# Moving the normalisation and block transpose of y, for one sequence in four, into the following slot

**Trace summary.** How to read it: one execution, slowest core, us unless ns; L and a number is a source line. 1 busy time by engine, 2 the same in 40 slices (tenths; PEclk the granted TensorE clock), 3 DMA queues, 4 the chain that set the end, 5 groups by cost and what they waited for, 6 DMA issues and landing times.

```text
span 566.4 us, 12117 instructions
## 1 busy us (share of the span) xinstructions
PE 520.5 (92%) x4267; PEld 403.8 (71%) x4267; DVE 398.0 (70%) x888; ACT 363.6 (64%) x1382; POOL 155.3 (27%) x149
## 2 busy tenths in 40 slices
PE   1999999989999999999999999999999999997576
PEld 1577676767777777777777787777787777775454
DVE  4756667677887777677778877677776666665393
ACT  1806575567765777777775767577777766677340
POOL 3131011032323222333324322222333222211145
PEclk9999999999999999999999999999999999998689
DMA  8643454144555655566555656465555444354113
GB/s 250 249 149 113 131 206 168 57 133 153 163 187 180 199 185 185 169 189 204 189 186 169 197 189 198 163 206 185 168 170 184 154 150 149 114 161 137 58 54 111
DMA packets 75923, 92.96 MB, mean 164 GB/s; under 512 B 8456, under 2 KB 48968, under 8 KB 75864
## 3 DMA queue, kind: packets, MB, share of 16 engines
q1 hardware_dynamic: 75592, 92.09, 49.4%
q0 software_dynamic: 160, 0.07, 0.0%
q10 hardware_dynamic: 112, 0.03, 0.0%
HBM read 54.89 MB, written 37.27 MB: 163 GB/s over the span
## 4 chain that ended last, share of the span: by engine, by line
PE 61%; ACT 18%; DVE 13%; POOL 3%; issue 3%; DMA 1%; ACTq 0%; DVEq 0%; POOLq 0%
PE bank_b L332 21%; PE bank_a L332 21%; ACT score L630 6%; ACT probs L630 6%; PE score L391 4%; PE bank_t L409 4%; PE bank_y L434 4%; PE bank_y L441 2%; DVE stats L909 2%; DVE y L901 2%; POOL rstd L747 1%; DVE y L922 1%; DMA yT<-in_mask_BxS_ff_dram 1%; ACT q_T L601 1%; DVE late L939 1%
## 5 line engine op out<-in xcount | busy, mean ns | idle before, releaser
L752 POOL TENSOR_TENSOR v<-v,mask_tab 128x512 f32<-128x512 f32 x32 | 33.4, 1045 | 238.8 <-DVE v L870 238.8
L659 ACT ACTIVATE hT_hi<-late 128x512 fp32r<-128x512 f32 x30 | 19.0, 632 | 115.1 <-DVE late L939 115.1
L630 ACT ACTIVATE probs<-score,neg_max 128x128 f32<-128x128 f32 x256 | 91.5, 440 | 0.0
L890 DVE COPY probsT<-bank_t 128x512 f32<-128x512 f32 x31 | 21.4, 691 | 95.8 <-PE bank_t L409 95.8
L630 ACT ACTIVATE score<-score,neg_max 128x128 f32<-128x128 f32 x248 | 85.6, 354 | 1.1
L876 DVE TENSOR_REDUCE neg_max<-score 128x4 f32<-128x512 f32 x128 | 79.2, 677 | 3.7 <-PE score L400 3.7
L630 ACT ACTIVATION_READ_ACCUMULATOR probs<-score,neg_max 128x1 f32 x256 | 72.1, 282 | 0.0
L747 POOL TENSOR_TENSOR rstd<-var,minus_half 128x1 f32<-128x1 f32 (+1 forms) x37 | 24.9, 679 | 115.2 <-DVE var L917 67.5
L332 PE MATMUL bank_a<-wo_hi,hT_hi 128*128 128x512 f32 x108 | 49.1, 454 | 6.5 <-POOL hT_lo L783 6.5
L630 ACT ACTIVATION_READ_ACCUMULATOR score<-score,neg_max 128x1 f32 x248 | 54.9, 221 | 0.0
L332 PE MATMUL bank_a<-zT_hi,wq_hi 128*128 128x512 f32 x128 | 53.2, 416 | 0.4 <-DVE res L944 0.4
(11 more groups left out here) (181 smaller groups left out, 1253.9 us busy)
## 6 DMA issues: line engine op xcount, KB each, us to landing
p_dram<-p_blocks SPq DMA_DIRECT2D x31, 512.0 KB, 3.8
p_turns<-p_dram SPq DMA_DIRECT2D x124, 128.0 KB, 2.6
late<-z_dram SPq DMA_DIRECT2D x152, 64.0 KB, 2.1
z<-in_x_dram SPq DMA_DIRECT2D x32, 256.0 KB, 3.1
res<-in_x_dram SPq DMA_DIRECT2D x32, 256.0 KB, 3.2
out_dram<-res SPq DMA_DIRECT2D x32, 256.0 KB, 2.0
z_dram<-late SPq DMA_DIRECT2D x28, 256.0 KB, 2.0
z_dram<-z_blocks SPq DMA_DIRECT2D x20, 256.0 KB, 2.3
```

The source lines that it names most:

```text
L630: last = act_fn(into[:, cols], score[h][:, cols], ACT.Exp, bias=neg_max[:, s % 2, c:c + 1], accum_out=exp_sum[:, s % 2, c:c + 1])
L752: nc.gpsimd.tensor_tensor(mine, mine, mask_tab[:, m:m + 1].broadcast_to([P, D]), ALU.mult).then_inc(v_masked, 1)
L890: V.tensor_copy(probsT[2], bank_t[:, :]).then_inc(pair_kept, 1)
```

**Timings so far.**

| what | value |
|---|---|
| profiled execution, time and span | 568.22 us, 566.4 us |
| busy PE, DVE, ACT, POOL | 92%, 70%, 64%, 27% |
| mean granted TensorE clock | 0.985 |
| chain that ended last, by engine | PE 61%, ACT 18%, DVE 13%, POOL 3% |
| of it DVE y L922, POOL rstd L747 | 1%, 1% |
| VectorE, normalise y (L922), mean of 32 | 540 ns |
| VectorE, block transpose of y (L928), mean of 28 | 712 ns |

**Reference program.**

```python
xn = layer_norm(x, norm_w, norm_b)                 # x: 32 sequences x 128 tokens x 512
q, k = xn @ q_w + q_b, xn @ k_w + k_b              # 16 heads of 32
att = softmax(einsum('bnhl,bmhl->bnmh', q, k) + (1 - mask) * -1e6, axis=2)
v = (xn @ v_w + v_b) * src_mask
y = einsum('bnmh,bmhl->bnhl', att, v)
e = silu(cond) @ emb_w + emb_b
scale, shift = split(e, 2)
h = layer_norm(y, sb_norm_w, sb_norm_b) * (1 + scale) + shift
out = x + silu(h) @ out_w + out_b
```

**Modification.** For n divisible by four (n = 0, 4, ... 24), `normalise_y(n)` and `block_z2(n)` go from slot n + 4 to slot n + 5, behind the four maxima and `split_moved_z` and ahead of the first `block_probs`. In SyncE's queue `put_z2(n)` goes from the end of slot n + 4 to slot n + 5, behind the loads and ahead of `put_probs`, and `move_z2(n)` from the beginning of slot n + 5 to right behind that put. The other sequences, and the last group, stay as they were.

```diff
@@ -291,7 +291,7 @@
             for s in range(SEQS + 3):
                 if within(s - 1) and s - 1 < LAST:
                     move_probs(s - 1)
-                if 0 <= s - 5 < SEQS - GB:
+                if 0 <= s - 5 < SEQS - GB and (s - 5) % GB:
                     move_z2(s - 5)
                 if ZD <= s + 6 < SEQS:
                     move_z(s + 6)
@@ -308,11 +308,14 @@
                     load_mask_parts(s // KT + 1)
                 if GB <= s - 3 < SEQS:
                     load_res(s - 3)
+                if 0 <= s - 5 < SEQS - GB and (s - 5) % GB == 0:
+                    put_z2(s - 5)
+                    move_z2(s - 5)
                 if s < LAST:
                     put_probs(s)
                 if s - 6 >= 0:
                     store(s - 6)
-                if 0 <= s - 4 < SEQS - GB:
+                if 0 <= s - 4 < SEQS - GB and (s - 4) % GB:
                     put_z2(s - 4)
                 if ZD <= s + 7 < SEQS:
                     put_z(s + 7)
@@ -1043,6 +1046,10 @@
                     split_z(s + 5, bank_y)
                 elif within(s + 5):
                     split_moved_z(s + 5)
+                if 0 <= s - 5 < SEQS - GB and (s - 5) % GB == 0:
+
+                    normalise_y(s - 5)
+                    block_z2(s - 5)
                 if s < LAST:
                     block_probs(s, 0)
                 if s + 6 < ZD:
@@ -1068,10 +1075,12 @@
                     split_w("o")
                 if within(s - 6):
                     add_out(s - 6, bank_a)
-                if within(s - 4):
+                if 0 <= s - 4 < SEQS - GB:
+                    if (s - 4) % GB:
+                        normalise_y(s - 4)
+                        block_z2(s - 4)
+                elif within(s - 4):
                     normalise_y(s - 4)
-                if 0 <= s - 4 < SEQS - GB:
-                    block_z2(s - 4)
                 if s + 6 < ZD:
                     normalise_z(s + 6)
                 if ZD <= s + 7 < SEQS:
```

**Predicted.** TensorE was taken as the bound, except once per group, where VectorE is late. Gains of 6 x 0.6 + 1.1 less 7 x 0.15 made 3.6 us; less another 0.9 us, the forecast was 565.0 us, range 561.8 to 568.5.

**Effect.** The edit hardly moved the run time (-0.45%).

The changed kernel has a median of 565.71 us (563.3 to 568.3, 13 runs) against 567.72 us for the kernel before (13 runs): ratio 0.9955, 95% interval 0.9937 to 0.9973, faster by about 0.45%. The ratio is estimated from all runs of both kernels; the quotient of the two medians alone is 0.9965, that of the means 0.9956.

The account below looks back on a forecast made before the run.

Parts of the forecast that it names:

- What bounds the stretch: Group's closing slot: VectorE is late, so maxima, exponentials and yT follow late and TensorE waits; 10.8 us in 12 waits overall.
- 0.6 us per group, bounded by GpSimd: Normalisation of z after the moments: it can't begin before GpSimd's rstd, about 301.92 instead of 302.52; gain 0.6 us per group.
- 0.9 us taken off for groups with shorter waits: Across the groups: 0.9 us deducted from the gain for those whose wait on yT is shorter than 0.6 us.
- 1.1 us for the last group: Last of the seven moved groups: no z behind it, so it may give its whole 1.1 us.
- The new place counted as free: VectorE behind the maxima: time in which it would later wait for turned probabilities, so the moved pair costs nothing there.
- 0.15 us per group for the late transfer: Put and moves issued later: modulation some 3 us late, SiLU about as late as VectorE reaches it; charge 0.15 us per group.
- the way to 570 us: Moved block lands 1 us later than estimated, VectorE stands at next SiLU, yT wait reappears; slower by over 0.3%: 0.14.

**Why the prediction was right, and which of its terms were off.**

The main cause of the measured gain of 2.0 us (565.71 against 567.72 us, ratio 0.9955) is that the normalisation of y and its block transpose no longer stand between a group's moments and the next maxima. That won 0.66 us in six groups and 1.84 us in the seventh, 5.8 us together, by the slot lengths of one profiled execution (a slot runs here from one turn of y to the next). Much of it, in most groups, was lost again one slot later, because the moved block's transfer lands too late for the modulation. With the modulation made to read the block of the sequence before, so that this one wait was gone in six groups while VectorE's work and the transfers stayed, the kernel took 563.79 us where the one before took 568.54 us on the same chip (ratio 0.9909), and four slots that had grown to 16.08 to 16.19 us were back at 15.25 to 15.27 us.

- **What bounds the stretch.** The prediction held that TensorE's turn of y waits there for a chain that runs from VectorE's moments over maxima and exponentials to the copy of y. It held: taking work off that chain shortened the slot from 16.48 to 15.82 us.
- **0.6 us per group, bounded by GpSimd.** It was said that z's normalisation would stand until GpSimd had the second rstd, so that of some 1.2 us only 0.6 us comes back. The trace shows that wait, 1.08 or 1.09 us in five groups and 1.70 us in the first, and a gain of 0.66 us. This step was right to a tenth of a microsecond.
- **0.9 us taken off for groups with shorter waits.** This step failed: all six groups won, the first too, whose slot fell from 15.12 to 14.46 us. No row stood behind the 0.9 us; in the trace of the kernel before, the seven waits on yT that end these slots run from 0.71 to 1.15 us, none of them under 0.6 us.
- **1.1 us for the last group.** Mis-sized: 1.84 us. No z follows there, so the pair (0.55 and 0.71 us) and the wait of 0.58 us for y's rstd all left the path: 0.58 + 0.55 + 0.71 = 1.84. With this group alone moved the kernel took 566.38 us against 568.54 us (ratio 0.9950), as much as all seven moves.
- **The new place counted as free.** Free for TensorE, yes, but not for the transfer: in five of the seven places the normalisation took 1.51 us instead of 0.54 us, and so the block was ready about 1 us later. That alone was neither enough for a loss nor needed for one: in one of these five groups nothing was lost, and in the group whose normalisation took 0.53 us the slot grew by 1.10 us.
- **0.15 us per group for the late transfer.** This is the term that missed most. No row gave the 0.15 us. Around 312 us the modulation started 4.8 us later relative to the turn of y (from 0.27 us ahead of it to 4.54 us behind), not 3 us. In the five groups that lost, 3.17 to 4.42 us went by from the put to the moves that wait for its landing, where 2.0 us had been reckoned, and the put stood for 0.03 to 0.86 us after its block was ready; in the two that lost nothing it was 2.47 and 2.07 us from put to moves. In the profiled execution five slots lost 0.83 to 1.10 us each, 4.6 us together where the term allowed 7 x 0.15 = 1.05 us. The mechanism itself had been named, as the way to 570 us: VectorE stands at the SiLU one slot later and the wait on yT comes back. It came in part, and not in every group: with only the first six groups moved, three of the six later slots lost anything, and the time was 567.6 us against 568.54 us.

So the forecast of 565.0 us was near because errors cancelled: 4.7 us less the 0.9 us taken off, 3.8 us, were counted as won where the slots show 5.8 us, and 1.05 us were counted as lost, where 5.8 us won and a gain of 2.0 us by the medians leave 3.8 us (3.2 us with the 0.45% of the ratio). That the loss was the transfer's and could be had back was shown by one line moved: with the put ahead of the slot's loads the kernel took 563.25 us against 568.54 us (ratio 0.9903), 5.3 of the 5.8 us.

**What to carry to other kernels.**

When work is moved off a late engine's path by one slot, follow its product as well as its time: here the pair found idle time on VectorE, but its product had two transfers to make and a consumer in the same slot. A put with the move that waits for it right behind it leaves the sync queue idle, here for 2.8 us (312.70 to 315.49 us); issue the put as soon as its data can be ready, and put independent loads between it and the move. Look first at the consumer's slack one slot later, and at the group in which the neighbour that bounds the gain (here z's rstd) is absent: here it won nearly three times as much as the others (1.84 us for 0.66).

**What the runs showed of the hardware that was not expected.**

The normalisation of y, 128x512, takes 0.54 us in its old place and in the other slots, but of the seven new places 0.53 us in the first, 1.26 us in the last and 1.51 us in the five between. In these five it began 0.58 us behind the start of GpSimd's addition of the output bias (308.63 and 309.21; 1.81 us long) and ended 0.28 us behind its end (310.44 and 310.72). In the first place the addition had ended at 121.55, half a microsecond before the normalisation began (122.07). The transpose that follows kept its 0.71 us. The Trainium skill, "SBUF — State Buffer", under "SBUF: two separate sides", states that VectorE in its two-port modes and GpSimd take a shared port pair as an exclusive lock, so that the later one stands until the first has ended. The trace agrees in that the normalisation ends only behind GpSimd's row and takes about a microsecond more; it ends only 0.28 us behind, though, where a whole normalisation takes 0.54 us. No run here moved GpSimd's addition away, so the cause of this delay is not shown.

The landing of one and the same put also varied. From its issue to the first move after it, the profile of the changed kernel has 4.42 us at 123 us, 3.17 us around 312 us, and 438.83 - 436.36 = 2.47 us in the group around 436 us, where nothing was lost one slot later. In that slot no x is loaded and no statistics of z are taken, so the landing is not the only difference. With the put issued ahead of the loads of its slot, four puts that had taken 3.17 to 3.79 us took 2.63 to 2.76 us. The 4.42 us stay open: with the put in the same place and only the first six groups moved, the put of that slot took 2.31 us (123.11 to 125.42).

```profile
436.36 0.34 SPq L265 DMA_DIRECT2D z_dram<-late  x1
438.83 1.75 SPq L272 DMA_DIRECT2D late<-z_dram  x4
```
